# A two-layer kernel: side turns of the second layer's attention split around the next unit, the relu's bias as a bf16 product, the softmax weights turned through memory

## The chip, the cores and the metric

The program runs on one core of a Trainium2 chip. The metric is the device time of one execution in microseconds (us); the profiled execution gives the span of the core and every instruction in it. TensorE is called PE here, VectorE DVE, ScalarE ACT, GpSimd POOL, and SyncE, which issues the DMAs, SP.

## The reference, cut to what matters

The input is one sequence of 2048 tokens with 128 features. Layer 1 (windowed attention and a ternary product) is computed by the same code before and after. Layer 2 is what the change touches:

```python
xn = _layernorm(x, axis=-1)
# attention: 16 heads of 8 features over all 2048 tokens
att = softmax(einsum('blhd,bmhd->blmh', q, k) * scale, axis=2)
opt = einsum('blmh,blhd->blhd', att, v).reshape(b, l, d)   # v of the token itself
a = opt @ w_out.T + b_out
# one expert, chosen by the mean of xn
h = relu(einsum('bnh,bhf->bnf', xn, w1) + c1[:, None, :])
f = einsum('bnf,bfh->bnh', h, w2) + c2[:, None, :]
x = x + a + f
```

The second product of this attention pairs each weight with v of the same token, so that the sum of a row's weights is all that is needed: per token and head a factor, the sum of the exponentials times one over itself after the two halves have been brought to one maximum. Layer 2 therefore computes all scores, takes maxima, exponentiates, sums, and multiplies v by the factor.

## The kernel before, in words

Layer 2's attention goes over 16 units of 128 tokens. A unit has 32 halves, one for each head and each half of the 2048 keys. A half is three steps: `score_half` (L1244, two PE products into two PSUM banks, 128x1024), `max_half` (L871, one DVE reduction over 1024 columns, which writes the negated maximum into `lnm`), and `exp_half` (L580, one ACT exponential in place with the sum in `lz`). The eight PSUM banks are four slots of two banks (`BUFS = 4`), used in a ring: turn p of a unit uses slot p mod 4.

Between the halves stand four side turns, which use a slot of the same ring. `TURNS` has 36 entries, 32 halves and the side turns at positions 14 (A), 20 (C), 26 (B) and 32 (D):

```python
OTHERS = {14: "A", 20: "C", 26: "B", 32: "D"}
```

- A and B each compute two of the four chunks of the expert's hidden layer: PE `hidden` (L1347), ACT `hidden` (L672), two relus with a bias column.
- C and D multiply two chunks each by the second expert matrix: PE `expert_out` (L1355), DVE `add_ffn` (L1021), which adds the result to `x1`.
- A also carries PE `replicate` (L1335), which transposes the factors of the unit before, and DVE `weigh` (L1006), which multiplies v by them out of PSUM. B also carries PE `attn_out` (L1341) and DVE `finish` (L1014).

The factors come from `combine` (L448) on POOL: the gap of each half to the row's maximum, which DVE `row_maxima` (L998) has reduced, an exponential on ACT after the half at position 3 (`combine_exp`, L668), a product, a sum, a power of minus one (`power`, L338) and a multiplication that repeats the factors into `frep`.

Each engine runs its own list in program order and waits on semaphores. What sets the order around the change is the table `TURNS`. PE's `wait_free` (L1364) makes turn p wait until the user of the slot four turns earlier is through: the exponential for a half, the addition for C and D, the relu (and what else reads that slot) for A and B. The first unit has its own table `FIRST` (`OPENING = {22: "A", 26: "B", 28: "C", 32: "D"}`), and 16 of its halves are done while layer 1 ends. Units 1 to 15 are a loop over `TURNS`. On SP the loop body reads the rows of q for the next unit (`read_q`, L283), waits for `finish`, and stores a tile of the output (L315).

Of the kernel before, what the change touches and what calls it, by code (L numbers as in the profile page):

```python
# [26 lines left out]
OTHERS = {14: "A", 20: "C", 26: "B", 32: "D"}  # L27
# [3 lines left out]
for _p in sorted(OTHERS):  # L31
    TURNS.insert(_p, OTHERS[_p])
AT = {v: k for k, v in OTHERS.items()}
# [3 lines left out]
OPENING = {22: "A", 26: "B", 28: "C", 32: "D"}  # L37
FIRST = list(HALVES)
for _p in sorted(OPENING):
    FIRST.insert(_p, OPENING[_p])  # L40
EARLY_SLOT = [0, 1, 0, 1, 0, 1, 2, 0, 1, 2, 0, 1, 2, 0, 1, 2]
# [13 lines left out]
def two_layers(nc, x, wq, wk, wv, wo, q_norm_w, k_norm_w, ffn_w, ln_gamma, ln_beta,  # L55
# [6 lines left out]
    with ExitStack() as ctx:  # L62
# [27 lines left out]
        c1T = sb("c1T", [P, FC])  # L90
# [47 lines left out]
        optT = sb("optT", [P, P])  # L138

# [13 lines left out]

        scr_q = nc.dram_tensor("scr_q", [len(PAIRS), P, S], BF16, kind="Internal").ap()
# [37 lines left out]
        mn_ready, h_ready = sem("mn_ready"), sem("h_ready")  # L192
# [28 lines left out]
        NWA, NWB = 13, 11  # L221

# [6 lines left out]
        def _(sp_):  # L229
# [69 lines left out]
            sp_.dma_start(c1T[:], b1[bass.ds(e, 1), :].rearrange("e (p f) -> p (e f)", f=FC)).then_inc(exp_in, 16)  # L299
            sp_.dma_start(w2e, W2[bass.ds(e, 1)].rearrange("e (p f) c -> p (e f) c", f=FC)).then_inc(exp_in, 16)  # L300
# [22 lines left out]
        def _(pool):  # L323
# [124 lines left out]
            def combine(t, last=False):  # L448
# [4 lines left out]
                n = t * 5  # L453
# [8 lines left out]
                pool.wait_ge(comb, n + 2)  # L462
                pool.tensor_tensor(fT[:, 4, 0:H1], w[:, :, 0], w[:, :, 1], ALU.add).then_inc(comb, 1)
                pool.wait_ge(comb, n + 3)
                if not last:
                    power(fT[:, 5, 0:H1], fT[:, 4, 0:H1], 1, H1).then_inc(comb, 1)
                pool.wait_ge(comb, n + 4)


                pool.tensor_tensor(frep[:].rearrange("p (d h) -> p d h", d=D1),  # L470
                                   fT[:, 4:5, 0:H1].broadcast_to([P, D1, H1]),
                                   fT[:, 5:6, 0:H1].broadcast_to([P, D1, H1]), ALU.mult).then_inc(comb, 1)


            pool.wait_ge(exp_in, 64)
            pool.tensor_tensor(outb[:, 2, :], outb[:, 0, :], outb[:, 1, :], ALU.add).then_inc(biased, 1)
# [5 lines left out]
            combine(T - 1, last=True)  # L482
# [3 lines left out]
        def _(act):  # L486
# [181 lines left out]
            def combine_exp(t):  # L668
                act.wait_ge(comb, t * 5 + 1)
                act.activation(fT[:, 2, :], fT[:, 1, :], ACT.Exp).then_inc(comb_e, 1)  # L670

            def hidden(t, g):  # L672

                act.wait_ge(h_done, t * 2 + g + 1)
                if later(t):
                    act.wait_ge(ffn_done, t * 2)
                b = 2 * (AT["AB"[g]] % BUFS)
# [5 lines left out]
            def attend(t, turns, lagged):  # L683
                for p, turn in turns:
                    if isinstance(turn, tuple):
                        exp_half(t, turn, 2 * (p % BUFS))
# [12 lines left out]
        def _(dve):  # L699
# [298 lines left out]
            def row_maxima(t):  # L998

                dve.wait_ge(l_max, (t + 1) * NC)  # L1000
                if later(t):
                    dve.wait_ge(comb, t * 5)
                dve.tensor_reduce(fT[:, 0, 0:H1], lnm[:, bass.ds(t, 1), :].rearrange("p a (h s) -> p (a h) s", s=NS),
                                  AX.X, ALU.min).then_inc(mn_ready, 1)

            def weigh(t):  # L1006

                dve.wait_ge(f_done, t + 1)
                if later(t):
                    dve.wait_ge(o_done, t)  # L1010
                dve.tensor_tensor(optT[:], vT[:, tok(t)], ps[:, 2 * (AT["A"] % BUFS) + 1, 0:P], ALU.mult
                                  ).then_inc(opt_ready, 1)

            def finish(t):  # L1014

                dve.wait_ge(o_done, t + 1)
                dve.wait_ge(ffn_added, (t + 1) * 2)
                xv = x1[:, bass.ds(t, 1), :].rearrange("p a c -> p (a c)")
                dve.tensor_tensor(xv, xv, ps[:, 2 * (AT["B"] % BUFS) + 1, 0:C], ALU.add).then_inc(o_ready, 1)

            def add_ffn(t, g):  # L1021
                dve.wait_ge(ffn_done, t * 2 + g + 1)
                if g:
                    dve.wait_ge(ffn_added, t * 2 + 1)
                elif not later(t):
                    dve.wait_ge(biased, 2)
                xv = x1[:, bass.ds(t, 1), :].rearrange("p a c -> p (a c)")
                dve.tensor_tensor(xv, xv, ps[:, 2 * (AT["CD"[g]] % BUFS), 0:C], ALU.add).then_inc(ffn_added, 1)

            def maxima(t, turns, lagged):  # L1030
                for p, turn in turns:
                    if isinstance(turn, tuple):
                        max_half(t, turn, 2 * (p % BUFS))
# [12 lines left out]
            row_maxima(T - 1)  # L1046
            dve.wait_ge(comb, (T - 1) * 5 + 3)
            dve.reciprocal(fT[:, 5, 0:H1], fT[:, 4, 0:H1]).then_inc(comb, 1)
            weigh(T - 1)
            finish(T - 1)  # L1050
# [3 lines left out]
        def _(pe):  # L1054
# [280 lines left out]
            def replicate(t):  # L1335


                pe.wait_ge(comb, t * 5 + 5)
                pe.transpose(ps[:, 2 * (AT["A"] % BUFS) + 1, 0:P], frep[:], ident[:]).then_inc(f_done, 1)

            def attn_out(t):  # L1341

                pe.wait_ge(opt_ready, t + 1)
                pe.matmul(ps[:, 2 * (AT["B"] % BUFS) + 1, 0:C], optT[:], w_outT[:], start=True, stop=True
                          ).then_inc(o_done, 1)

            def hidden(t, g):  # L1347

                for n in range(2):
                    f = 2 * g + n  # L1350
                    last = pe.matmul(ps[:, 2 * (AT["AB"[g]] % BUFS), n * P:(n + 1) * P], w1e[:, f:FF:FC],  # L1351
                                     xn1T[:, tok(t)], start=True, stop=True)
                last.then_inc(h_done, 1)

            def expert_out(t, g):  # L1355

                pe.wait_ge(h_ready, t * 2 + g + 1)
                for n in range(2):
                    f = 2 * g + n
                    last = pe.matmul(ps[:, 2 * (AT["CD"[g]] % BUFS), 0:C], hT[:, f, :], w2e[:, f, :],  # L1360
                                     start=(n == 0), stop=(n == 1))
                last.then_inc(ffn_done, 1)

            def wait_free(p, t, turns, lagged):  # L1364

                q, s, lg = p - BUFS, t, lagged
# [9 lines left out]
                if q < 0:  # L1376
                    q, s, lg = q + len(TURNS), t - 1, True
                user = turns[q]
                if isinstance(user, tuple):
                    pe.wait_ge(l_slots, s * NC + (HALVES.index(user) + 1))  # L1380
                elif user in "CD":
                    pe.wait_ge(ffn_added, s * 2 + (1 + "CD".index(user)))
                else:
                    pe.wait_ge(h_ready, s * 2 + (1 + "AB".index(user)))
                    if lg:
                        pe.wait_ge(opt_ready if user == "A" else o_ready, s)

            def attend(t, turns, lagged):
                first = turns is FIRST
                for p, turn in enumerate(turns):  # L1390
                    if first and p < EARLY:
                        continue
                    b = 2 * (p % BUFS)
                    wait_free(p, t, turns, lagged)
# [11 lines left out]
                    if turn == "A" and lagged:  # L1406
# [57 lines left out]
```

## Time and profile before

| what | value |
|---|---|
| median of 3 runs | 855.53 us (855.4 to 857.05) |
| the profiled execution's own time | 855.98 us |
| its span | 854.2 us |
| loop over units 1 to 15 | about 287 to 847 us of the span |
| DVE busy | 93% |
| ACT busy | 92% |
| PE busy | 72% |
| POOL busy | 22% |

The page gives for each engine the busy time and its share. A pipelined engine's instructions overlap by a little, so that for a row of like instructions the distance from start to start is the cost, not the duration of one. A piece of the timeline gives the start, the busy time and the count of like instructions in a row, and in brackets the idle time ahead with what ended it.

### The profile page before, as it was taken

The page shows a single profiled execution, that of the slowest core. Times are in us where ns is not written, and L with a number is a line of the kernel's source. Part 1 is how long each engine was busy: PE and PEld are TensorE (multiplying, and loading weights), DVE is VectorE, ACT ScalarE, POOL GpSimd, SP SyncE. Part 2 cuts the span into 40 slices and gives each one's busy share as a digit, 9 for nine tenths or more (in the row PEclk, how much of TensorE's full clock was granted, in tenths as well). Part 3 has the DMA queues.
Part 4 walks back from the last instruction along what each step waited for, and adds up shares of the span by engine and source line. Part 5 has one row for each costly group of instructions (what it writes and reads, how often), then busy time and mean ns, then how long its engine had stood idle before and what let it go on. Part 6 is the DMA issues. An engine that isn't in the chain of part 4 may idle for free.

```text
span 854.2 us, 14081 instructions
## 1 busy us (share of the span) xinstructions
PE 611.1 (72%) x3259; PEld 310.1 (36%) x3259; DVE 790.7 (93%) x1553; ACT 781.9 (92%) x1848; POOL 190.9 (22%) x249
## 2 busy tenths in 40 slices
PE   4779999999876576666657666665756666576664
PEld 4668888888742121211212121121212112121211
DVE  6788878888879999999999999999999999999996
ACT  3687888788779999999999999999999999999997
POOL 4724544554442101011010101001010101101010
PEclk9999999999985555555555555555555555555555
DMA  6000111111212000000000000000000000000000
GB/s 179 2 1 21 25 33 37 35 23 34 51 41 56 10 13 9 21 0 21 3 18 12 9 21 0 21 3 18 12 9 21 0 21 3 19 12 9 21 0 6
DMA packets 61632, 18.28 MB, mean 21 GB/s; under 512 B 54695, under 2 KB 61228, under 8 KB 61484
## 3 DMA queue, kind: packets, MB, share of 16 engines
q1 hardware_dynamic: 61612, 18.05, 8.8%
q8 instruction: 8, 0.13, 0.1%
q14 instruction: 12, 0.10, 0.0%
HBM read 10.70 MB, written 4.19 MB: 17 GB/s over the span
## 4 chain that ended last, share of the span: by engine, by line
ACT 37%; issue 27%; PE 23%; DVE 10%; SPq 1%; DMA 1%; ACTq 1%; POOL 0%; DVEq 0%; POOLq 0%
ACT ps L586 34%; DVE lnm L875 5%; PE ps L1177 4%; PE ps L1196 4%; PE ps L1225 4%; PE ps L1208 3%; PE ps L1241 3%; ACT xkT L680 2%; PE ps L1317 2%; PE ps L1247 1%; ACT sp L567 1%; DVE yTs L737 1%; PE ps L1181 1%; PE ps L1182 1%; DVE st L709 1%
## 5 line engine op out<-in xcount | busy, mean ns | idle before, releaser
L875 DVE TENSOR_REDUCE lnm<-ps 128x1024 f32 (+1 forms) x512 | 586.9, 1216 | 4.4 <-PE ps L1247 4.3
L586 ACT ACTIVATE ps<-ps,lnm 128x1024 f32<-128x1024 f32 x512 | 557.5, 1091 | 7.5 <-DVE lnm L875 4.0
L1247 PE MATMUL ps<-kst,xnT 48*128 48x512 bf16 x1024 | 302.7, 602 | 177.9 <-ACT ps L586 171.4
L1247 PEld LDWEIGHTS ps<-kst,xnT 48*128 48x128 bf16 x1024 | 52.1, 101 | 409.0 <-ACT ps L586 379.3
L457 POOL TENSOR_TENSOR fT<-fT,lnm 128x32 f32<-128x32 f32 x16 | 3.9, 246 | 466.2 <-ACT ps L586 466.2
L586 ACT ACTIVATION_READ_ACCUMULATOR ps<-ps,lnm (+1 forms) x512 | 102.1, 199 | 0.0
L567 ACT ACTIVATE sp<-sp,z 128x128 f32<-128x128 f32 x256 | 98.8, 393 | 0.5 <-DVE z L833 0.5
L423 POOL TENSOR_TENSOR sp<-sp,z 128x512 f32<-128x512 f32 x64 | 65.3, 1041 | 103.3 <-DVE z L863 103.3
L833 DVE CUSTOM_DVE_ANT_0 sp<-ps,biasm 128x128 f32<-128x128 f32 x240 | 53.2, 287 | 9.0 <-PE ps L1196 7.4
L1360 PE MATMUL ps<-xkT 128*128 128x128 f32 x128 | 39.1, 461 | 15.4 <-ACT ps L586 15.4
L567 ACT ACTIVATION_READ_ACCUMULATOR sp<-sp,z 128x1 f32 x256 | 49.4, 193 | 0.0
L340 POOL TENSOR_TENSOR fT<-fT,cst 128x16 f32<-128x16 f32 x15 | 43.6, 2908 | 1.2
L1360 PEld LDWEIGHTS ps<-xkT 128*128 128x128 f32 x128 | 29.7, 323 | 31.5 <-ACT ps L586 31.1
L1351 PE MATMUL ps<-xn1T,xkT 128*128 (+1 forms) x128 | 36.8, 443 | 0.5 <-ACT ps L586 0.5
L1196 PE MATMUL ps<-ks,qs 64*128 64x128 f32 x512 | 36.9, 284 | 0.3 <-DVE ks L911 0.2
L1225 PE MATMUL ps<-pTs,vs 128*64 128x256 f32 x256 | 34.7, 390 | 2.2 <-ACT pTs L488 1.0
L1177 PE MATMUL ps<-xqf,wqT 128*128 (+1 forms) x256 | 32.6, 281 | 3.8 <-DVE yTs L737 1.6
L1208 PE MATMUL ps<-ident,sp 128*128 128x128 f32 x256 | 34.8, 278 | 0.0
L1196 PEld LDWEIGHTS ps<-ks,qs 64*128 64x128 f32 x512 | 31.1, 187 | 5.7 <-issue 5.7
L1351 PEld LDWEIGHTS ps<-xn1T,xkT 128*128 128x128 f32 x128 | 32.6, 327 | 1.5 <-ACT ps L586 1.0
L1177 PEld LDWEIGHTS ps<-xqf,wqT 128*128 128x128 f32 x256 | 29.8, 191 | 7.1 <-issue 7.1
L1241 PEld LDWEIGHTS ps<-woT,yTs 128*128 128x128 f32 x256 | 30.9, 192 | 1.6 <-issue 0.9
(163 smaller groups left out, 640.4 us busy)
## 6 DMA issues: line engine op xcount, KB each, us to landing
xnT<-scr_q SPq DMA_DIRECT2D x64, 96.0 KB, 2.4
kst<-parts SPq DMA_DIRECT2D x96, 32.0 KB
scr_q<-parts SPq DMA_DIRECT2D x16, 96.0 KB, 2.0
xs<-in_L_attn_x SPq DMA_DIRECT2D x4, 256.0 KB, 3.2
biasm<-in_alibi SPq DMA_DIRECT2D x1, 1024.0 KB, 5.5
scr_q<-parts SPq DMA_DIRECT2D x16, 64.0 KB, 1.8
out<-x SPq DMA_DIRECT2D x16, 64.0 KB, 1.6
pTs<-in_L_attn_wq SPq DMA_DIRECT2D x4, 128.0 KB
```

The costliest lines, as they stand in the source:

```text
L423: pool.tensor_tensor(sp[:, u, hs, :], sp[:, u, hs, :], z0[:, u, 2, hs].unsqueeze(2).broadcast_to([P, 4, P]), ALU.mult).then_inc(probs_read ...
L567: last = act.activation(sp[:, u, s, :], sp[:, u, s, :], ACT.Exp, bias=z0[:, u, 0, s:s + 1], scale=1.0 if isinstance(t, int) and t == 0 els ...
L586: act.activation(bank(b, 2), bank(b, 2), ACT.Exp, bias=col(lnm), accum_out=col(lz)).then_inc(l_slots, 1)
L875: dve.tensor_reduce(lnm[:, bass.ds(t, 1), i:i + 1].rearrange("p a b -> p (a b)"), bank(b, 2), AX.X, ALU.max, negate=True).then_inc(l_max, 1)
L1177: last = pe.matmul(qv[:, j // 4, j % 4 // 2, j % 2], wqT[:, j, :], xqT[:, tok(t)], start=True, stop=True)
L1196: last = pe.matmul(ps[:, 2 * h + r, (2 * b + a) * P:(2 * b + a + 1) * P], qs[rr, u, 4 * h + 2 * a + b, :], ks[rr, u, h, b, :], start=True, ...
L1208: last = pe.transpose(ps[:, 4 + r, s * P:(s + 1) * P], sp[:, u, 8 * h + 4 * r + s, :], ident[:])
L1225: last = pe.matmul(ps[r * HD:(r + 1) * HD, 6, b * 256:(b + 1) * 256], vs[:, u, b, g * HD:(g + 1) * HD], pTs[:, h, 4 * r + 2 * b:4 * r + 2 ...
L1241: pe.matmul(ps[:, b, 0:C], yTs[:, u, j, :], woT[:, j, :], start=(j == 0), stop=False)
L1247: last = pe.matmul(ps[:, b + n, :], qst[r:r + ROWS, h, :], kst[r:r + ROWS, c, h, :], start=True, stop=True)
L1351: last = pe.matmul(ps[:, 2 * (AT["AB"[g]] % BUFS), n * P:(n + 1) * P], w1e[:, f:FF:FC], xn1T[:, tok(t)], start=True, stop=True)
L1360: last = pe.matmul(ps[:, 2 * (AT["CD"[g]] % BUFS), 0:C], hT[:, f, :], w2e[:, f, :], start=(n == 0), stop=(n == 1))
```

## The change

What it does:

- The unit still has 36 turns and the ring four slots. The side turns stand at 10 (C), 16 (A), 24 (D) and 30 (B). C and D of a unit now work on the hidden layer of the unit before.
- A and B: PE `hidden` starts with one bf16 product of 12 rows (the bias in three bf16 parts, `c1k`, against a table of ones, `sel`), 256 columns wide, which puts the bias into PSUM; then the product of the first chunk; the second chunk's product comes after the next turn's scores. ACT does one relu of 256 columns with no bias operand, after the exponential of the next turn.
- C: `expert_out` for chunks 0 and 1, and DVE `add_expert`. D: `expert_out` for chunks 2 and 3, whose bank stays open; after the next turn's scores PE adds `attn_out` into the same bank, and DVE `finish` adds the sum of both to `x1` after the next turn's maximum.
- DVE `row_maxima` and `weigh` are gone from the loop. POOL takes two differences and a minimum with zero in place of the row maximum; it multiplies the factors at 128x16 into `fcol`; SP writes `fcol` transposed to memory (`scr_f`), waits, and reads it back repeated over 128 partitions (`frow`); POOL multiplies v by it (128x128).
- The first unit's table has only A (22) and B (29). After the loop come `expert_out` for all chunks of the last unit and its factors, computed by DVE.
- The parts of the bias and the table of ones are made by POOL once, and three DMAs place the parts, before the first A.

```diff
-OTHERS = {14: "A", 20: "C", 26: "B", 32: "D"}
+LAGGED = {10: "C", 16: "A", 24: "D", 30: "B"}
-OPENING = {22: "A", 26: "B", 28: "C", 32: "D"}
+OPENING = {22: "A", 29: "B"}
+SHIFT = len(FIRST) % BUFS
...
+            sp_.wait_ge(c1_step, 4)
+            for j in range(3):
+                sp_.dma_start(c1k[j * FC:(j + 1) * FC, :], c1p[:, j, :]).then_inc(c1_in, 16)
             with sp_.Fori(1, T) as t:
...
                 read_q(t, 1)
+                sp_.wait_ge(comb, t * 7)
+                sp_.dma_start(scr_f.rearrange("h n -> n h"), fcol[:],
+                              allow_slow_non_contiguous=True).then_inc(f_out, 16)
+                sp_.wait_ge(f_out, t * 16)
+                sp_.dma_start(frow[:], scr_f.unsqueeze(0).broadcast_to([D1, H1, P])).then_inc(f_in, 16)
                 sp_.wait_ge(o_ready, t)
...
                 pool.wait_ge(l_slots, (t + 1) * NC)
-                pool.wait_ge(mn_ready, t + 1)
-                pool.tensor_tensor(d, fT[:, 0, 0:H1].unsqueeze(2).broadcast_to([P, H1, NS]), m,
-                                   ALU.subtract).then_inc(comb, 1)
+                pool.tensor_tensor(d[:, :, 0], m[:, :, 1], m[:, :, 0], ALU.subtract).then_inc(comb, 1)
+                pool.tensor_tensor(d[:, :, 1], m[:, :, 0], m[:, :, 1], ALU.subtract).then_inc(comb, 1)
+                pool.wait_ge(comb, n + 2)
+                pool.tensor_scalar(fT[:, 1, :], fT[:, 1, :], 0.0, None, ALU.min).then_inc(comb, 1)
...
+                pool.tensor_tensor(fcol[:], fT[:, 4, 0:H1], fT[:, 5, 0:H1], ALU.mult).then_inc(comb, 1)
+            def weigh(t):
+                pool.wait_ge(f_in, (t + 1) * 16)
+                pool.tensor_tensor(optT[:], vT[:, tok(t)], frow[:], ALU.mult).then_inc(opt_ready, 1)
...
-            def hidden(t, g):
+            def hidden(t, g, b):
                 act.wait_ge(h_done, t * 2 + g + 1)
...
-                for n in range(2):
-                    f = 2 * g + n
-                    last = act.activation(hT[:, f, :], ps[:, b, n * P:(n + 1) * P], ACT.Relu, bias=c1T[:, f:f + 1])
-                last.then_inc(h_ready, 1)
+                act.activation(hT[:, 2 * g:2 * g + 2, :].rearrange("p a b -> p (a b)"), ps[:, b, 0:2 * P], ACT.Relu
+                               ).then_inc(h_ready, 1)
...
-                    if turn in ("A", "B"):
-                        hidden(t, "AB".index(turn))
+                    former = order[p - 1] if p > 0 else None
+                    if former in ("A", "B"):
+                        hidden(t, "AB".index(former), 2 * slot(t, p - 1))
...
-                    if lagged and p == 1:
-                        row_maxima(t - 1)
-                    if lagged and turn == "A":
-                        weigh(t - 1)
-                    if lagged and turn == "B":
-                        finish(t - 1)
-                    if turn in ("C", "D"):
-                        add_ffn(t, "CD".index(turn))
+                    if turn == "C":
+                        add_expert(t - 1, b)
+                    if p > 0 and TURNS[p - 1] == "D" and lagged:
+                        finish(t - 1, 2 * slot(t, p - 1))
...
+                if n == 0:
+                    pe.matmul(ps[:, b, 0:2 * P], c1k[:], sel[:, 2 * g:2 * g + 2, :].rearrange("p a b -> p (a b)"),
+                              start=True, stop=False)
+                f = 2 * g + n
+                last = pe.matmul(ps[:, b, n * P:(n + 1) * P], w1e[:, f * P:(f + 1) * P],
+                                 xn1T[:, tok(t)], start=False, stop=(n == 1))
...
                     if turn in ("A", "B"):
-                        hidden(t, "AB".index(turn))
-                    if turn in ("C", "D"):
-                        expert_out(t, "CD".index(turn))
+                        hidden(t, "AB".index(turn), b, 0)
+                    if p > 0 and turns[p - 1] in ("A", "B"):
+                        hidden(t, "AB".index(turns[p - 1]), 2 * slot(t, p - 1), 1)
+                    if turn == "C":
+                        expert_out(t - 1, (0,), b, True)
+                    if turn == "D":
+                        expert_out(t - 1, (1,), b, False)
+                    if p > 0 and turns[p - 1] == "D":
+                        attn_out(t - 1, 2 * slot(t, p - 1))
```

How the tables order the engines at the places that the prediction speaks of. First PE at turn A in the loop (`ps<-kst,xnT` are the scores of a half). Before:

```order
L1247 MATMUL ps<-kst,xnT 128x512 x2
L1380 REGISTER_ALU
L1338 ISA
L1339 MATMUL ps<-ident,frep 128x128
L1351 ISA
L1351 MATMUL ps<-xn1T,xkT 128x128 x2
L1380 REGISTER_ALU
L1247 MATMUL ps<-kst,xnT 128x512 x2
```

In the change:

```order
L1413 MATMUL ps<-sel,c1k 128x256
L1416 ISA
L1416 MATMUL ps<-xn1T,xkT 128x128
L1447 REGISTER_ALU
L1309 MATMUL ps<-kst,xnT 128x512 x2
L1416 MATMUL ps<-xn1T,xkT 128x128
L1447 REGISTER_ALU
L1309 MATMUL ps<-kst,xnT 128x512 x2
```

The transposition is gone, the bias product is new, and one of the two hidden products has moved behind the next scores.

ACT at the same turn, before (one exponential stands at each end):

```order
L586 ACTIVATE ps,lz<-ps,lnm 128x1024
L674 ISA
L680 ACTIVATE xkT<-ps,c1T 128x128 x2
L584 REGISTER_ALU
L586 ISA
L586 ACTIVATE ps,lz<-ps,lnm 128x1024
```

In the change:

```order
L644 ACTIVATE ps,lz<-ps,lnm 128x1024
L732 ISA
L734 REGISTER_ALU
L735 ACTIVATE xkT<-ps 128x256
L642 REGISTER_ALU
L644 ISA
L644 ACTIVATE ps,lz<-ps,lnm 128x1024
```

Two relus became one; the exponential ahead of it was that of turn 13, the last before A, and is now that of turn 17, the first after A.

SP's loop body, before (rows of q, output):

```order
L308 ISA
L286 ISA
L286 DMA xnT<-scr_q 48x8x128 x2
L286 ISA
L286 DMA xnT<-scr_q 48x8x128 x2
L315 ISA
L315 DMA out<-x 128x128
```

In the change:

```order
L305 DMA xnT<-scr_q 48x8x128 x2
L305 ISA
L305 DMA xnT<-scr_q 48x8x128 x2
L337 REGISTER_ALU
L338 DMA scr_f<-fcol 128x16x1
L340 REGISTER_ALU
L341 DMA frow<-scr_f 128x1x128
L343 ISA
L343 DMA out<-x 128x128
```

The write of the factors, element by element, and their read stand between the second read of q and the store.

## Rows read from the trace of the kernel before

**Rows 1.** The page, part 1: busy us, share and count by engine.
```profile
PE 611.1 (72%) x3259; PEld 310.1 (36%) x3259; DVE 790.7 (93%) x1553; ACT 781.9 (92%) x1848; POOL 190.9 (22%) x249
```

**Rows 2.** The chain that ended last, two pieces one unit apart: start, us, what.
```profile
404.08 2.24 ACT ps L586 x4
...
441.54 2.25 ACT ps L586 x4
```

**Rows 3.** Timeline of DVE, one unit: start, us, what, idle ahead and its releaser.
```profile
412.94 0.28 DVE L1011 TENSOR_TENSOR optT<-vT,ps 128x128 f32<-128x128 f32 x1
413.23 5.75 DVE L875 TENSOR_REDUCE lnm<-ps 128x1024 f32 x5
418.89 0.28 DVE L1028 TENSOR_TENSOR x<-x,ps 128x128 f32 x1
419.09 5.74 DVE L875 TENSOR_REDUCE lnm<-ps 128x1024 f32 x5
424.75 0.28 DVE L1019 TENSOR_TENSOR x<-x,ps 128x128 f32 x1
425.22 5.75 DVE L875 TENSOR_REDUCE lnm<-ps 128x1024 f32 x5 [0.19 <-PE ps L1247]
...
436.74 0.18 DVE L1003 TENSOR_REDUCE fT<-lnm 128x16 f32 x1
```

**Rows 4.** Timeline, ACT and PE's weight loads around A and behind C.
```profile
414.27 0.62 ACT L680 ACTIVATE xkT<-ps,c1T 128x128 f32<-128x128 f32 x2
...
414.94 0.11 PEld L1247 LDWEIGHTS ps<-kst,xnT 48*128 48x128 bf16 x2 [0.41 <-ACT xkT L680]
...
420.44 1.09 ACT L586 ACTIVATE ps<-ps,lnm 128x1024 f32<-128x1024 f32 x1
```

**Rows 5.** Timeline of PE at C.
```profile
417.13 1.22 PE L1360 MATMUL ps<-xkT 128*128 128x128 f32 x4 [0.49 <-ACT ps L586]
418.29 0.61 PE L1247 MATMUL ps<-kst,xnT 48*128 48x512 bf16 x2
```

**Rows 6.** Timeline of the first unit, from its turn 16 to the loop.
```profile
262.56 1.57 SPq L274 DMA_DIRECT2D scr_q<-parts  x3
...
267.23 8.00 DVE L875 TENSOR_REDUCE lnm<-ps 128x1 f32<-128x1024 f32 x7
...
269.73 1.30 PE L1351 MATMUL ps<-xn1T,xkT 128*128 128x128 f32 x4 [0.52 <-ACT ps L586]
...
274.90 0.61 PE L1247 MATMUL ps<-kst,xnT 48*128 48x512 bf16 x2
275.55 1.23 DVE L875 TENSOR_REDUCE lnm<-ps 128x1 f32<-128x1024 f32 x1 [0.32 <-PE ps L1247]
...
286.90 0.17 DVE L1003 TENSOR_REDUCE fT<-lnm 128x16 f32 x1
```

**Rows 7.** Timeline of ACT in layer 1: two copies out of PSUM, 256 columns, no bias operand.
```profile
38.60 0.39 ACT L605 ACTIVATE vs<-ps 128x256 f32<-128x256 f32 x1 [2.79 <-PE ps L1182]
38.88 0.36 ACT L606 ACTIVATE vs<-ps 64x256 f32<-64x256 f32 x1
```

**Rows 8.** Timeline of ACT and POOL, the factors of a unit; groups by line, one of POOL.
```profile
440.43 0.22 ACT L670 ACTIVATE fT<-fT 128x32 f32<-128x32 f32 x1
...
441.43 2.91 POOL L340 TENSOR_TENSOR fT<-fT,cst 128x16 f32<-128x16 f32 x1
...
L470 POOL TENSOR_TENSOR frep<-fT 128x128 f32<-128x128 f32 x16 | 7.2, 453 | 1.6 <-DVE fT L1048 0.4
```

**Rows 9.** The page, parts 3 and 6: the DMA queue, and an issue with its us to landing.
```profile
q1 hardware_dynamic: 61612, 18.05, 8.8%
...
xnT<-scr_q SPq DMA_DIRECT2D x64, 96.0 KB, 2.4
```

**Rows 10.** Timeline of the end: the last exponential's sum, the transposition of the factors.
```profile
847.76 0.19 ACT L586 ACTIVATION_READ_ACCUMULATOR ps<-ps,lnm  x1
...
850.18 0.45 PE L1339 MATMUL ps<-ident,frep 128*128 128x128 f32 x1 [5.16 <-POOL frep L470]
```

More of the change, by code:

```diff
@@ L138, in two_layers @@
         optT = sb("optT", [P, P])
+        fcol = sb("fcol", [P, H1])
+        frow = sb("frow", [P, P])
         wq_nat = pTs[:].rearrange("p a b c -> p (a b) c")[:, 0:CH, :]
@@ L221, in two_layers, with slot, turn_bank @@
         NWA, NWB = 13, 11
+        def slot(t, p):
+            return p % BUFS if isinstance(t, int) and t == 0 else (p + SHIFT) % BUFS
+        def turn_bank(name):
+            return 2 * ((TURNS.index(name) + SHIFT) % BUFS)
         def x1_bank(t):
@@ L465, in combine @@
[L465 to L472, printed above, removed]
+                pool.wait_ge(comb, n + 5)
+                power(fT[:, 5, 0:H1], fT[:, 4, 0:H1], 1, H1).then_inc(comb, 1)
@@ L481, in _ @@
                 combine(t)
-            combine(T - 1, last=True)
+                weigh(t)
         @block.scalar
@@ L1014, in finish, with weigh_last, add_expert @@
-            def finish(t):
+            def weigh_last(b):
+                dve.wait_ge(f_done, 1)
+                dve.wait_ge(o_done, T - 1)
+                dve.tensor_tensor(optT[:], vT[:, tok(T - 1)], ps[:, b + 1, 0:P], ALU.mult).then_inc(last_opt, 1)
+            def add_expert(t, b):
+                dve.wait_ge(ffn_done, t * 2 + 1)
+                dve.wait_ge(biased, 2)
+                xv = x1[:, bass.ds(t, 1), :].rearrange("p a c -> p (a c)")
+                dve.tensor_tensor(xv, xv, ps[:, b, 0:C], ALU.add).then_inc(ffn_added, 1)
@@ L1016, in finish @@
+            def finish(t, b):
                 dve.wait_ge(o_done, t + 1)
-                dve.wait_ge(ffn_added, (t + 1) * 2)
+                if not (isinstance(t, int) and t == T - 1):
+                    dve.wait_ge(ffn_added, t + 1)
                 xv = x1[:, bass.ds(t, 1), :].rearrange("p a c -> p (a c)")
[L1019 to L1028, printed above, removed]
+                dve.tensor_tensor(xv, xv, ps[:, b, 0:C], ALU.add).then_inc(o_ready, 1)
@@ L1332, in _ @@
             tiles(pe, step, 2)
[L1335 to L1366, printed above, removed]
+            def replicate(t, b):
+                pe.wait_ge(comb, t * 7 + 7)
+                pe.transpose(ps[:, b + 1, 0:P], frep[:], ident[:]).then_inc(f_done, 1)
@@ new lines, in attn_out, with hidden @@
+            def attn_out(t, b):
+                if isinstance(t, int) and t == T - 1:
+                    pe.wait_ge(last_opt, 1)
+                else:
+                    pe.wait_ge(opt_ready, t + 1)
+                pe.matmul(ps[:, b, 0:C], optT[:], w_outT[:], start=False, stop=True).then_inc(o_done, 1)
+            def hidden(t, g, b, n):
+                if n == 0:
[4 more added lines that the diff above has]
+                                 xn1T[:, tok(t)], start=False, stop=(n == 1))
+                if n == 1:
+                    last.then_inc(h_done, 1)
@@ new lines, in expert_out, with wait_free @@
+            def expert_out(t, gs, b, whole):
+                for g in gs:
+                    pe.wait_ge(h_ready, t * 2 + g + 1)
+                    for n in range(2):
+                        f = 2 * g + n
+                        last = pe.matmul(ps[:, b, 0:C], hT[:, f, :], w2e[:, f, :],
+                                         start=(f == 2 * gs[0]), stop=(whole and f == 2 * g + 1))
+                    last.then_inc(ffn_done, 1)
+            def wait_free(p, t, turns):
+                q = p - BUFS
@@ L1376, in wait_free @@
                 if q < 0:
[L1377 to L1382, printed above, removed]
[L1383 to L1386 removed]
+                    pe.wait_ge(l_slots, t * NC + (q + 1))
+                elif isinstance(turns[q], tuple):
+                    pe.wait_ge(l_slots, t * NC + (HALVES.index(turns[q]) + 1))
+                elif turns[q] == "C":
+                    pe.wait_ge(ffn_added, t)
+                elif turns[q] == "D":
+                    pe.wait_ge(o_ready, t)
+                else:
+                    pe.wait_ge(h_ready, t * 2 + (1 + "AB".index(turns[q])))
             def attend(t, turns, lagged):
@@ L1392, in attend @@
                         continue
-                    b = 2 * (p % BUFS)
-                    wait_free(p, t, turns, lagged)
+                    b = 2 * slot(t, p)
+                    wait_free(p, t, turns)
                     if isinstance(turn, tuple):
```

116 lines of the change are left out of this document (77 added, 39 removed).

## The prediction

> **What bounds the kernel now.** I read the page's busy shares first: DVE 93%, ACT 92%, PE 72%, POOL 22% [rows 1]. DVE and ACT are too close for a share to decide, so I took one unit of the loop. The chain of waits shows its length: the same piece recurs after 441.54 - 404.08 = 37.46 us [rows 2], and 15 units are 562 of the 854 us. The reader is to see in DVE's timeline [rows 3] that it never rests but once: five maxima take 418.89 - 413.23 = 5.66 us, 1.132 from start to start, and 32 of them 36.22. What is left, 1.24 us, is all side work: the weighing 413.23 - 412.94 = 0.29, two additions of 0.20 (418.89 to 419.09), `finish` with the one wait for PE 0.47 (424.75 to 425.22), and some 0.08 for the row maximum. ACT needs less: 32 exponentials of 1.09, four relus at some 0.25 each and the small exponential, about 36.0 of 37.46; it follows DVE, and the exponential starts 420.44 - 419.09 = 1.35 us after the start of its maximum [rows 3, 4]. So DVE's list is the bound, and each us that leaves it is worth a us, as long as the ring of four slots keeps it fed.
>
> **DVE's list after the change.** Row maximum (0.08) and weighing (0.29) leave, three passes over `x1` (C, D, B) with their wait, 0.87, become two of 0.20: 36.22 + 0.40 = 36.62 if DVE never waits. That would be 0.84 less per unit.
>
> **What the ring gives back.** The relu of A now comes after the exponential of the turn behind A, and its slot is free only then, for turn 20. Counted from the start of the maximum of turn 17: its exponential starts at 1.35 and takes 1.09, the relu starts at 2.44. Two relus took 0.62 [rows 4]; one of 256 columns with no bias operand I take as the copy of 256 columns, 0.39 [rows 7], being nearest in shape, operand and source. End at 2.83. PE's weight load followed the relu's end, 414.27 + 0.62 = 414.89, by 0.05 [rows 4], so at 2.88; from the start of PE's pair to the maximum that waited for it, 275.55 - 274.90 = 0.65 [rows 6]. Turn 20's maximum can begin at 3.53; DVE is through with turns 17 to 19 after 3 x 1.132 = 3.40. Wait: 0.13 for A, and the same for B, 0.26 per unit. Bounds: none, if the relu's cost were the 0.28 between the two copies' starts [rows 7]; 0.36 each with the 0.62 of the pair as it is now.
>
> At D, DVE has no addition ahead of the next maximum any more. PE's expert products hold the scores back by 418.29 - 417.13 = 1.16 [rows 5]; the maximum could start 0.65 after 418.29, at 418.94, where DVE was free at 418.89 [rows 3]: 0.05 per unit (bounds 0 and 0.2). At C the addition still covers it. `attn_out` runs under the maximum of turn 25 and costs nothing. At A, PE's block shrinks (no transposition, one hidden product behind the next scores), so turn 17 is not late; the moved product ends about when turn 18's scores may start, so a slip there would only shorten the wait at 20.
>
> Unit after: 36.62 + 0.26 + 0.05 = 36.93, 0.53 less; **15 units: -8.0 us** (bounds: -12.6 with no waits, +1.2 with 0.36 twice and 0.2).
>
> **ACT** after: 34.9 + two relus of about 0.28 + 0.12 = 35.6, not a bound.
>
> **The way through memory** lies beside the maxima as long as it is in time. It starts at the small exponential (440.43), whose place in the unit stays; POOL's differences and minimum ahead of it (three passes of about 0.25 for the one of before) have three halves' time. POOL's power ends 441.43 + 2.91 = 444.34 [rows 8], 3.9 after, and `fcol` is ready at 4.3. `attn_out` at turn 25 comes: turn 3's exponential to turn 17's is 12 halves and one addition, 13.8, less 1.1 for the start; from there turn 20's exponential starts 3.7 later, its slot is PE's after 1.3, the expert products take 1.2, turn 25's scores 0.6: 19.4 or a little more after the small exponential. The multiplication is 0.45 [rows 8], some 0.2 for hand-overs. The read back has 128 packets; I give it the 2.4 of the reads of q [rows 9]. What is left for the write is 19.4 - 4.3 - 2.4 - 0.7 = 12.0 us. It has 2048 elements, 128 for each of 16 DMA engines. A packet took 8.8% x 854 x 16 / 61612 = 19.5 ns in the mean [rows 9]: 2.4 + 2.5 = 4.9 us, in time by 7. SP waits meanwhile, with the store and the next read of q behind it; both are wanted only at turn 25 and later. Cost 0.
>
> The Trainium skill, "DMA: Bandwidth & Descriptors", Rules for kernel authors, says that a strided last dimension lowers to one descriptor per element; no row here shows such a transfer. The same section of the Trainium skill puts a plain DMA with a rearranged pattern at a 19-fold difference against a hardware transposition and warns off it; were that to be applied to the 2.4 us, it would be some 46 us, and every unit 34 us late, over 500 us in all (an estimate from that page of the Trainium skill). The sum goes by the packets.
>
> **The first unit.** From 267.23 to 286.90 DVE does 16 maxima [rows 6], 18.11; the other 1.56 are additions and waits at A to D. With A and B alone 0.26 remain: **-1.3** (bounds -1.6, 0). New is PE's wait for the bias parts: SP issues them after the last writes, which are issued by 262.56 + 1.57 = 264.13 and land some 2.4 later, 266.5; three issues at 1.57 / 3 = 0.52, the last landing at about 270.0, beside A's 269.73. A's shorter block takes that up: 0, at worst 1 us once.
>
> **The end.** From the last exponential's sum (847.95) to the transposition (850.18) pass 2.23 [rows 10], with POOL and DVE in turn. After: small exponential 0.3, three short DVE passes at about 0.2 to 0.25 (the row maximum's 0.18 [rows 3] and a wait), the repeated product 0.3: some 1.3. **-1.0** (bounds -1.5, +0.5). The expert's products fit beside.
>
> **Sum.** -8.0 - 1.3 - 1.0 = -10.3 on the profiled execution's 855.98: 845.7. The median shown stands 0.45 lower: **845.2 us**.
>
> **Rivals.**
> - The slot comes back late. For it: the relu moved a full exponential later, and the row of now is 0.62. With 0.36 at A and at B a unit is 36.22 + 0.40 + 0.72 + 0.05 = 37.39, 0.07 less: -1.0, first unit -0.8, end -1.0: 852.7. Against: 256 columns took 0.39. Chance 0.13.
> - The factors come late, slower than before. One mechanism: PE waits for `opt_ready` at turn 25, with all scores queued behind it. It decides at (12.0 - 2.4) / 128 = 75 ns per element, four times the mean packet; each us beyond costs 15. At 95 ns the write is 14.6, 2.6 late, +39 - 10.3: about 884 us. For: packets of 4 bytes, scattered, not shown here; against: 7 us of slack at the mean, whose packets are of 293 bytes (18.05 MB / 61612) [rows 9]. The rule of the Trainium skill quoted above ("DMA: Bandwidth & Descriptors") is this case at its strongest. Chance 0.12.
> - DVE never waits: relu and hand-overs short. 36.62 per unit: -12.6 - 1.5 - 1.0: 840.5. Chance 0.12.
> - No change (gain on DVE given back by waits that I don't see, in a ring with a turn fewer of slack): 855. Chance 0.04.
>
> **How the numbers follow.** The forecast has 0.59. Its own bounds, with the first two good rivals beside, make the range 841.0 to 852.8; outside are the late factors, no change and the far end of the third. A measurement here can tell about 0.2%, 1.7 us, from no change. Faster by more than that: forecast, the late slot and the waitless case, 0.84; within: 0.04; slower: 0.12.
>
> **What would show it.** DVE's timeline with 1.13 from maximum to maximum, two additions per unit, idle pieces of 0.1 to 0.2 at turns 20 and 34 released by PE, whose own loads there are released by the relu's line; a unit of 36.9 us in the chain; relu rows near 380 ns. Right for the memory way: the write's landing under 12 us and no wait of PE for POOL's multiplication. Wrong: relu waits above 0.3, a PE wait at `attn_out`, maxima further apart than 1.13 in rows with no idle time, or units as short as 36.6.

## The result, and the profile after

The changed kernel takes 849.62 us in the median of 6 runs (848.37 to 850.86), against 856.12 (855.40 to 857.05, 6 runs) of the kernel before beside it: ratio 0.9918, 95% interval 0.9906 to 0.9931, 6.5 us faster. The profiled execution took 848.52 us, 7.46 less than the one of before; 845.7, 10.3 less, had been worked out for it.

The busy shares have hardly moved [rows 1]:

```profile
PE 625.0 (74%) x3276; PEld 311.1 (37%) x3276; DVE 787.2 (93%) x1510; ACT 775.8 (92%) x1816; POOL 202.9 (24%) x297
```

The chain of waits gives the unit, two pieces one unit apart (start, us, what):

```profile
401.27 2.25 ACT ps L644 x4
...
438.42 2.24 ACT ps L644 x4
```

438.42 - 401.27 = 37.15 us against 37.46 [rows 2]; over the loop the distance is 37.14. The forecast was 36.93. DVE's timeline around the side turns, taken in narrow windows so that each maximum has its row:

```profile
405.61 0.27 DVE L1067 TENSOR_TENSOR x<-x,ps 128x128 f32 x1
405.81 1.21 DVE L933 TENSOR_REDUCE lnm<-ps 128x1024 f32 x1
...
411.47 1.21 DVE L933 TENSOR_REDUCE lnm<-ps 128x1024 f32 x1
412.70 1.23 DVE L933 TENSOR_REDUCE lnm<-ps 128x1024 f32 x1
413.84 1.21 DVE L933 TENSOR_REDUCE lnm<-ps 128x1024 f32 x1
415.10 1.23 DVE L933 TENSOR_REDUCE lnm<-ps 128x1024 f32 x1
...
418.50 1.21 DVE L933 TENSOR_REDUCE lnm<-ps 128x1024 f32 x1
419.69 1.23 DVE L933 TENSOR_REDUCE lnm<-ps 128x1024 f32 x1
420.83 0.28 DVE L1075 TENSOR_TENSOR x<-x,ps 128x128 f32 x1
421.02 1.22 DVE L933 TENSOR_REDUCE lnm<-ps 128x1024 f32 x1
```

Two additions of 0.20 and 0.19 are left of DVE's side work, as the change says. No row has a bracket with idle time, and yet DVE waits. From start to start a maximum costs 1.13 us, but turn 18 begins 1.23 after 17 (412.70), turn 20 begins 1.26 after 19 (415.10), turn 25 begins 1.19 after 23 (419.69). Two rows in sequence overlap by 0.08 (1.21 - 1.13), so that waits of 0.10 and 0.13 leave only 0.02 and 0.05 between the rows, and one of 0.05 leaves nothing: the distances between starts show them. With the same at B (0.09 at turn 32, 0.13 at 34) the waits sum to some 0.5 us: 32 x 1.131 + 0.39 + 0.5 = 37.1.

The same stretch on ACT and PE:

```profile
411.95 0.61 PE L1309 MATMUL ps<-kst,xnT 48*128 48x512 bf16 x2
412.82 1.09 ACT L644 ACTIVATE ps<-ps,lnm 128x1024 f32<-128x1024 f32 x1
413.92 0.38 ACT L735 ACTIVATE xkT<-ps 128x256 f32<-128x256 f32 x1
414.35 0.20 PEld L1309 LDWEIGHTS ps<-kst,xnT 48*128 48x128 bf16 x4 [1.30 <-ACT xkT L735]
```

The steps from the maximum of turn 17 came as worked out, but for the last: exponential at 1.35, relu at 2.45, its end at 2.83 (0.38 for the 256 columns), PE's load at 2.88. Then the maximum at 415.10 - 414.35 = 0.75, not 0.65.

The way through memory, as the timelines of SP, POOL and PE show it:

```profile
404.42 0.39 SPq L338 DMA_DIRECT2D scr_f<-fcol  x1
414.77 0.62 SPq L341 DMA_DIRECT2D frow<-scr_f  x1
...
417.48 0.45 POOL L504 TENSOR_TENSOR optT<-vT,frow 128x128 f32<-128x128 f32 x1 [13.09 <-DMA frow<-scr_f]
...
419.48 0.80 PE L1408 MATMUL ps<-w_outT,optT 128*128 128x128 f32 x2
```

And the write among the DMA issues (count, KB each, median us to landing):

```profile
scr_f<-fcol SPq DMA_DIRECT2D x15, 8.0 KB, 10.4
```

The write lands after 10.4 us in the median, where 4.9 had been estimated. `optT` is ready at 417.93 and used at 419.48, 1.5 us to spare out of the 7 that had been counted on.

The first unit and the end (DVE's maximum of the first unit's turn 18 and, 16 halves on, that of the loop's turn 2; ACT and PE at the end):

```profile
266.93 1.21 DVE L933 TENSOR_REDUCE lnm<-ps 128x1 f32<-128x1024 f32 x1
...
285.14 1.21 DVE L933 TENSOR_REDUCE lnm<-ps 128x1024 f32 x1
...
841.23 0.19 ACT L644 ACTIVATION_READ_ACCUMULATOR ps<-ps,lnm  x1
...
842.73 0.45 PE L1400 MATMUL ps<-ident,frep 128*128 128x128 f32 x1 [2.58 <-DVE frep L1108]
```

16 maxima take 18.21 us against 19.67 [rows 6], 1.46 less (1.3 expected). From the last sum (841.42) to the transposition pass 1.31 us against 2.23 [rows 10], 0.92 less (1.0 expected). With 15 x 0.32 = 4.8 for the loop this makes 7.2 of the 7.46.

### The profile page after: what moved, and what is told of

Its sections match the earlier page's. It is cut to its first block, busy times and chain, and to the rows that moved or that the text cites. A ratio compares the mean times of both kernels' runs of the same rounds, so it can differ in the third digit from the quotient of the medians.

```text
span 846.7 us, 14028 instructions
## 1 busy us (share of the span) xinstructions
PE 625.0 (74%) x3276; PEld 311.1 (37%) x3276; DVE 787.2 (93%) x1510; ACT 775.8 (92%) x1816; POOL 202.9 (24%) x297
## 4 chain that ended last, share of the span: by engine, by line
ACT 34%; issue 27%; PE 23%; DVE 12%; SPq 1%; ACTq 1%; DMA 1%; DVEq 0%; POOL 0%
ACT ps L644 32%; DVE lnm L933 7%; PE ps L1239 4%; PE ps L1258 4%; PE ps L1287 4%; PE ps L1270 3%; PE ps L1303 3%; PE ps L1379 2%; PE ps L1309 1%; ACT sp L625 1%; DVE yTs L795 1%; PE ps L1243 1%; PE ps L1244 1%; DVE st L767 1%; PE ps L1370 0%
## 5 line engine op out<-in xcount | busy, mean ns | idle before, releaser
L1309 PE MATMUL ps<-kst,xnT 48*128 48x512 bf16 x1024 | 297.5, 604 | 154.3 <-ACT ps L644 121.4
L485 POOL TENSOR_TENSOR fT<-lnm 128x16 f32 x15 | 3.3, 217 | 230.6 <-ACT ps L644 230.6
L504 POOL TENSOR_TENSOR optT<-vT,frow 128x128 f32<-128x128 f32 x15 | 6.8, 454 | 195.4 <-DMA frow<-scr_f 195.4
L1416 PE MATMUL ps<-xn1T,xkT 128*128 (+1 forms) x128 | 50.9, 501 | 0.0
```

The source lines that it names most:

```text
L1309: last = pe.matmul(ps[:, b + n, :], qst[r:r + ROWS, h, :], kst[r:r + ROWS, c, h, :], start=True, stop=True)
L1416: last = pe.matmul(ps[:, b, n * P:(n + 1) * P], w1e[:, f * P:(f + 1) * P], xn1T[:, tok(t)], start=False, stop=(n == 1))
```

## The experiments

All are edits of the kernel after, timed beside the kernel before. Units are read as the distance of one POOL addition to the next unit's. e6, e7 and e12 were run once each.

### The relu ahead of the exponential: e1_relu_first

```diff
                     b = 2 * slot(t, p)
+                    former = order[p - 1] if p > 0 else None
+                    if former in ("A", "B"):
+                        hidden(t, "AB".index(former), 2 * slot(t, p - 1))
                     if isinstance(turn, tuple):
                         exp_half(t, turn, b)
...
-                    former = order[p - 1] if p > 0 else None
-                    if former in ("A", "B"):
-                        hidden(t, "AB".index(former), 2 * slot(t, p - 1))
```

> Edit: ACT does the relu of A and B ahead of the next turn's exponential instead of behind it. Theory (the ring's slot comes back late): the slot of A is free an exponential (1.09 us) earlier, so that VectorE's waits at turns 20 and 34 (0.13 us each) go; the waits at turns 18 and 32 (0.10, scores behind the second hidden product) and at D (0.06) stay. A unit of 36.84 us in place of 37.14, 4.5 us less in all: about 844 to 845 us, ratio to the kernel before about 0.986. Rival (the chain over the exponential decides, and the relu's 0.28 us only moves in front of it): unit unchanged at 37.1 or longer, ratio 0.992 or above.

Measured: 847.19 us, ratio 0.9885 (0.9864 to 0.9907). The undisturbed units are 36.89 long, 36.84 expected. The maxima of turns 19 and 20:

```profile
414.79 1.21 DVE L933 TENSOR_REDUCE lnm<-ps 128x1024 f32 x1
...
415.93 1.22 DVE L933 TENSOR_REDUCE lnm<-ps 128x1024 f32 x1
```

415.93 - 414.79 = 1.14 in place of 1.26: the wait at turn 20 is gone, and likewise the one at 34. But three of fourteen units stand out, with 37.00, 37.39 and 37.21, and the waits for the attention product name another releaser than in the kernel after:

```profile
PEld ps L1408 <- POOL optT L504: 6.5, 12, 1.0
```

(total us, times, longest; in the kernel after the same line reads:)

```profile
PEld ps L1408 <- issue: 6.5, 15, 0.4
```

Here the write landed after 11.6 us in the median, and PE waited for POOL. The late factors, one of the rivals of the prediction, appear once the unit is shorter; see e11 below.

### Two relus in place of one: e2_two_relus

```diff
-                act.activation(hT[:, 2 * g:2 * g + 2, :].rearrange("p a b -> p (a b)"), ps[:, b, 0:2 * P], ACT.Relu
-                               ).then_inc(h_ready, 1)
+                for n in range(2):
+                    last = act.activation(hT[:, 2 * g + n, :], ps[:, b, n * P:(n + 1) * P], ACT.Relu,
+                                          bias=cst[:, 3:4])
+                last.then_inc(h_ready, 1)
```

> Edit: two relus of 128 columns with a bias operand (of zeros) in place of one of 256 without; PE's products unchanged. Theory (the relu's end frees the slot): 0.62 in place of 0.38 us, so the waits at turns 20 and 34 grow by 0.24 each, unit 37.62, 7.2 us more, about 857 us, ratio about 1.000. Rival (the waits are PE's own and the relu is covered): unit 37.1 to 37.2, ratio 0.992.

Measured: 858.42 us, ratio 1.0014 (1.0004 to 1.0024). The chain, two pieces one unit apart, and the maximum of turn 20:

```profile
404.96 2.25 ACT ps L644 x4
...
442.59 2.24 ACT ps L644 x4
```

```profile
419.03 1.22 DVE L935 TENSOR_REDUCE lnm<-ps 128x1024 f32 x1 [0.29 <-PE ps L1311]
```

37.63 a unit, 0.49 more; 37.62 was expected. So the end of the relu is what turn 20 waits for, and each of its 0.24 us is paid in full. One relu without a bias operand in place of two with one is worth 0.49 x 15 = 7.3 us: without it the whole change would have brought nothing. What the bias operand costs of this and what the second instruction, the run does not separate.

### The loops written out: e3_unrolled

```diff
-            with dve.Fori(1, T) as t:
+            for t in range(1, T):
                 maxima(t, list(enumerate(TURNS)), True)
```

The same on ACT and PE.

> Edit: the loops over units 1 to 15 on PE, VectorE and ScalarE are written out. Theory (each hand-over between engines costs 0.10 us more inside a loop, where addresses and counts come from registers: 0.75 against 0.65 us from PE's start to the maximum, 1.35 against 1.26 from the maximum to the exponential): the waits at turns 18, 20, 25, 32 and 34 shrink from 0.52 us in sum to about 0.1; unit 36.7, 6.7 us less, about 842 to 843 us, ratio about 0.984. Rival (the 0.10 comes from elsewhere, such as the fp32 products ahead): unit stays near 37.1, ratio 0.992; or fetching the longer program costs time.

Measured: 844.02 us, ratio 0.9846 (0.9827 to 0.9865); unit 36.69 (36.7 expected) but for two of 36.95 and 37.19. The write landed after 11.4 us in the median here, and PE waited for POOL's product up to 1.1 us. At A, PE's load of turn 20 and its maximum:

```profile
413.47 0.13 PEld L1309 LDWEIGHTS ps<-kst,xnT 48*128 48x128 bf16 x4 [1.30 <-ACT xkT L735]
...
414.13 1.23 DVE L933 TENSOR_REDUCE lnm<-ps 128x1 f32<-128x1024 f32 x1
```

414.13 - 413.47 = 0.66 in place of 0.75, with the same products on PE. The extra 0.10 of a hand-over belongs to the loop. Which part of the loop's code costs it (the address of the result from a register, or the count to wait for) these runs don't separate.

### DVE's work put back as ballast: e4_dve_ballast

```diff
+                    if lagged and p == 1:
...
+                        dve.tensor_reduce(bal[:], lnm[:, bass.ds(t - 1, 1), :].rearrange("p a (h s) -> p (a h) s", s=NS),
+                                          AX.X, ALU.min).then_inc(ballast, 1)
+                    if lagged and turn == "A":
+                        dve.tensor_tensor(bal2[:], vT[:, tok(t - 1)], ident[:], ALU.mult).then_inc(ballast, 1)
```

> Edit: VectorE does again what left it, as ballast whose result nobody reads: a minimum over the unit's maxima behind turn 1 and a product of 128x128 at turn A. Theory (VectorE's list is the bound): the minimum adds 0.09, the product 0.29, of which 0.10 falls into the wait at turn 18; 0.28 per unit, 4 us in all, ratio about 0.996 to 0.997. Rival (the ring is the bound, VectorE has slack): under 0.1 per unit, ratio 0.992.

Measured: 854.75 us, ratio 0.9970 (0.9960 to 0.9981), unit 37.44, 0.30 more. The product and the maximum of turn 17, and the maximum of turn 20:

```profile
414.05 0.28 DVE L1091 TENSOR_TENSOR bal<-vT,ident 128x128 f32<-128x128 f32 x1
414.25 1.21 DVE L936 TENSOR_REDUCE lnm<-ps 128x1024 f32 x1
...
417.89 1.22 DVE L936 TENSOR_REDUCE lnm<-ps 128x1024 f32 x1 [0.16 <-PE ps L1319]
```

DVE's list is the bound: the two instructions cost 0.30 x 15 = 4.5 us of the loop. But the 0.28 expected was reached by luck. The product costs 414.25 - 414.05 = 0.20, not 0.29, and no part of it falls into the wait at turn 18. From turn 17 to turn 20 pass 417.89 - 414.25 = 3.64 us against 3.63 (415.10 - 411.47) without ballast: the ring's wait of 0.23 stays whole and stands at turn 20 alone.

Where the kernel before had 0.29 from the weighing to the next maximum [rows 3], 0.09 was therefore a wait for PE. Its scores for that maximum:

```profile
412.47 0.61 PE L1247 MATMUL ps<-kst,xnT 48*128 48x512 bf16 x2
```

The maximum began at 413.23, 0.76 later, as in the other places in the loop where it waits for PE.

### Both hidden products in one turn: e5_unsplit

On top of e1_relu_first:

```diff
-                if n == 0:
-                    pe.matmul(ps[:, b, 0:2 * P], c1k[:], ...
-                f = 2 * g + n
+                pe.matmul(ps[:, b, 0:2 * P], c1k[:], ...
+                for n in range(2):
+                    f = 2 * g + n
...
-                    if p > 0 and turns[p - 1] in ("A", "B"):
-                        hidden(t, "AB".index(turns[p - 1]), 2 * slot(t, p - 1), 1)
```

> Edit: on top of the relu ahead of the exponential (e1_relu_first), both hidden products stand in turn A (and B) again, not one of them behind the next turn's scores. Theory (PE's block ahead of the scores of turn 17 sets when its maximum can start): the block is 0.33 + 1.16 us in place of 1.13, so the maxima of turns 17 and 31 wait 0.32 each in place of 0.10 at turns 18 and 32; unit 36.89 + 0.44 = 37.33, about 6.6 us more than e1_relu_first, ratio about 0.996. Rival (a full slot stands ready and hides the block): unit 36.9, ratio 0.9885.

Measured: 852.97 us, ratio 0.9945 (0.9928 to 0.9962), unit 37.30, 0.41 more than e1_relu_first. The maximum of turn 17:

```profile
414.07 1.23 DVE L933 TENSOR_REDUCE lnm<-ps 128x1024 f32 x1 [0.24 <-PE ps L1309]
```

The split is worth what PE's shorter block saves, some 6 us over the loop.

### What the write costs: e6_half_write, e7_late_write, e12_spread_write

In e6 half of the elements are written, and the factors of heads 8 to 15 are left out. In e7 half as many elements again are written. In e12 the same number is written spread out, and rows of a weight matrix are read back in place of the factors:

```diff
-                sp_.dma_start(scr_f.rearrange("h n -> n h"), fcol[:],
+                sp_.dma_start(scr_f[0:H1 // 2].rearrange("h n -> n h"), fcol[:, 0:H1 // 2],
...
-                sp_.dma_start(frow[:], scr_f.unsqueeze(0).broadcast_to([D1, H1, P])).then_inc(f_in, 16)
+                sp_.dma_start(frow[:], scr_f[0:H1 // 2].unsqueeze(0).broadcast_to([2 * D1, H1 // 2, P])).then_inc(f_in, 16)
```

> Edit: only the factors of the first 8 heads are written transposed (1024 elements in place of 2048) and read back twice; the factors of heads 8 to 15 are left out, the result is another. Theory (the write's time is per element): landing near 2 + (11 - 2) / 2 = 6.5 us in place of 10.4 to 11.6; all units 37.14, no unit stretched. Rival (a fixed latency of a write to memory): landing stays above 9 us.

```diff
+                sp_.dma_start(scr_g.rearrange("h n -> n h"), fcol[:, 0:H1 // 2],
+                              allow_slow_non_contiguous=True).then_inc(f_out, 16)
-                sp_.wait_ge(f_out, t * 16)
+                sp_.wait_ge(f_out, t * 32)
```

> Edit: a second transposed write of 8 heads into an unused table follows the first and is waited for too (3072 elements in all). Theory (the way through memory has about 1.5 us left, then every us is a us per unit): both land after about 15.5 to 16.5 us, 3.5 to 4 beyond what is left; unit about 40.5 to 41.5, PE's attention product waits for GpSimd, in all 50 to 65 us slower than the kernel after: 900 to 915 us. Rival (the wait is covered by full slots): under 5 us slower.

```diff
+        scr_s = nc.dram_tensor("scr_s", [H1, P, 16], F32, kind="Internal").ap()
...
-                sp_.dma_start(scr_f.rearrange("h n -> n h"), fcol[:],
+                sp_.dma_start(scr_s.rearrange("h n k -> n h k")[:, :, 0], fcol[:],
...
-                sp_.dma_start(frow[:], scr_f.unsqueeze(0).broadcast_to([D1, H1, P])).then_inc(f_in, 16)
+                sp_.dma_start(frow[:], wq[0:H1, :].unsqueeze(0).broadcast_to([D1, H1, P])).then_inc(f_in, 16)
```

> Edit: the same 2048 elements are written to a table in which each has 64 bytes of its own (16 elements apart); what is read back is 16 rows of a weight matrix, so the factors are left out and the result is another. Theory (the write lands late because many small writes meet in the same piece of memory): landing falls from 10.4 to 11.6 us to under 6 us. Rival (2048 writes to memory drain at their own rate wherever they go): landing stays at 10 us or above.

The issues of the three (queue, count, KB, median us to landing), first e6, then e7, then e12:

```profile
scr_f<-fcol SPq DMA_DIRECT2D x15, 4.0 KB, 9.7
```

```profile
scr_f<-fcol SPq DMA_DIRECT2D x15, 8.0 KB, 12.1
scr_g<-fcol SPq DMA_DIRECT2D x15, 4.0 KB, 17.4
```

```profile
scr_s<-fcol SPq DMA_DIRECT2D x15, 8.0 KB, 4.4
```

Half the elements land after 9.7 us where 6.5 had been expected, hardly sooner than all: a price per element does not hold. Spread to 64 bytes each, all 2048 land after 4.4. e6 took 850.54 us and e12 848.54, with units of 37.14 as in the kernel after, since the write was in time there already. Before e12 ran, the queue's view of the kernel after over the 11 us from 404 on had pointed there (a digit is the busy share of 0.275 us in tenths):

```profile
DMA  0000067774000000000000000000000000000000
GB/s 0 0 0 0 0 6 7 7 7 4 0 0 0 0 0 0 0 0 0 0 0 0 0 0 0 0 0 0 0 0 0 0 0 0 0 0 0 0 0 0
DMA packets 2064, 0.01 MB, mean 1 GB/s; under 512 B 2064, under 2 KB 2064, under 8 KB 2064
```

The engines are through with all 2064 packets by about 406.8, 2.4 us after the issue and some 1.4 after the first packet; the estimate gave the packets 2.5. The landing is reported at about 414.7. In the 8 us between, the view shows no packet, and most of them go when neighbouring elements no longer lie side by side. So it is the dense placing that costs. That writes to one piece of memory hold each other up would explain it, but e12 also spreads the table over 16 times the memory: which of the two helps, and of what size such a piece would be, no run tells.

e7 took 950.75 us, more than the 900 to 915 expected, since the two writes took longer together (17.4 us). The price per us late holds: with 0.5 between the issues the landing came some 7.5 us later than the kernel after's, the read took some 0.8 more in the mean, 1.5 were to spare, which makes 6.8 a unit; the spans differ by (949.0 - 846.7) / 15 = 6.8. DVE at the end of one such wait:

```profile
405.91 0.29 DVE L1078 TENSOR_TENSOR x<-x,ps 128x128 f32 x1 [6.61 <-PE ps L1411]
```

### The small exponential earlier: e9_early_exp, e11_looped_all

```diff
-                    if lagged and p == 3:
+                    if lagged and p == 1:
                         combine_exp(t - 1)
```

> Edit: ScalarE's small exponential of the factors stands behind the exponential of turn 1 in place of turn 3, so that the way through memory begins 2.2 us earlier. Theory (in some runs and units the transposed write lands late, 11 us and more, and stretches a unit): unit 37.14 with no unit stretched, the median falls by 0 to 1.5 us against the kernel after, 848.3 to 849.5, and runs lie closer together; ratio 0.990 to 0.992. Rival (the scatter is from elsewhere): median and scatter as with the kernel after (848.4 to 850.9).

Measured: 850.05 us (848.60 to 850.99), ratio 0.9917 (0.9904 to 0.9930), unit 37.14. Nothing is gained, and the scatter stays: in the kernel after the write was in time. The kernel before scatters as much (855.4 to 858.7 beside it). Where the scatter of some 2 us comes from was not tested, but in the two profiled executions, 850.03 us here and 848.52 in the kernel after, the difference of 1.5 stands ahead of the loop. The maximum of the loop's turn 2 began at 285.14 there and here at:

```profile
286.60 1.22 DVE L933 TENSOR_REDUCE lnm<-ps 128x1024 f32 x1
```

In front of it the granted TensorE clock differs. The five us from 235 on, first the kernel after, then e9 (span; busy us of PE, PEld, DVE, ACT, POOL; clock; DMA):

```profile
235.00:240.00 5.00, 4.46 (x38) 3.36 (x36) 4.53 (x10) 5.00 (x20) 4.71 (x6) 1.00 0.03 7
235.00:240.00 5.00, 5.00 (x30) 4.15 (x30) 3.06 (x6) 3.93 (x18) 3.41 (x5) 0.66 0.03 7
```

The clock was 1.00 of full speed in the one and 0.66 in the other. The profiled execution of the kernel before has 1.00 there too, so that this is no part of the 7.46 us.

e11 is this edit on top of e1_relu_first.

> Edit: as before it, but with the loops kept: relu ahead of the exponential and small exponential behind turn 1. Theory: unit 36.89 without the stretched units that e1_relu_first showed (37.00 to 37.39 in four of fourteen, 0.9 us in sum): 846 us, ratio about 0.9875. Rival (the stretched units come from elsewhere): as e1_relu_first, 847.2, ratio 0.9885.

Measured: 846.08 us, ratio 0.9879 (0.9862 to 0.9895). All fourteen units are 36.88 to 36.90: the stretched ones of e1_relu_first were the late write's. The intervals of the two overlap; the rows settle it, not the times.

### All together: e10_all

e3_unrolled, e1_relu_first and e9_early_exp in one.

> Edit: three together on the kernel after: loops of PE, VectorE and ScalarE written out, relu ahead of the exponential, small exponential behind turn 1. Theory: with the short hand-overs and the early slot no wait is left at turns 18, 20, 32 and 34 and no unit is stretched by the late write: unit 36.6 to 36.65 against 36.69 with the loops written out alone, some 1 to 2 us less than e3_unrolled, 842 to 843 us, ratio about 0.983. It would be the fastest version. Rival (VectorE's own list of 36.6 plus unseen costs): as e3_unrolled, 844, ratio 0.9846.

Measured: 842.55 us (841.36 to 842.84), ratio 0.9829 (0.9814 to 0.9843), the lowest median of all versions; its interval overlaps that of e3, and the unit (36.60 against 36.69) tells the two apart. In the loop the chain holds DVE alone; one unit of it, pieces under 2 us left out:

```profile
714.12 18.95 DVE lnm L933 x17
733.27 2.34 DVE lnm L933 x2
735.81 13.45 DVE lnm L933 x12
750.71 18.95 DVE lnm L933 x17
```

750.71 - 714.12 = 36.59, and 32 x 1.131 + 0.39 = 36.58: no wait is left, and further gain in this stage must come from DVE's own list, 36.2 of it maxima.

## Why the prediction came out as it did

- **DVE's list as the bound, and what leaves it.** The bound was right: e4 puts 0.29 of work back and the unit grows by 0.30. The 0.84 less if DVE never waits is borne out by e10, 36.59 against 37.46. But of the 0.29 read as weighing only 0.20 was DVE's work; the other 0.09 was a wait for PE, which left because PE's block at A shrank.
- **The ring.** The mechanism was right, the size not: this is the step that failed, and it leaves 6.5 us of a forecast gain of 10.3. I took 0.65 us from PE's start to the waiting maximum from a row of the first unit [rows 6]. That code is written out; in the loop the hand-over is 0.75, as e3 shows by removing the loop. The one wait of the loop before would have said it: its pair had started at 424.47, the maximum at 425.22. With 0.75 the wait at turn 20, counted from turn 17, is 0.23 in place of 0.13. A and B measured 0.23 and 0.22 as sums of two waits (18 and 20, 32 and 34), 0.45 for 0.26.
- **The wait at D** measured 0.05, as forecast, by luck. The hand-over was 0.10 too short here as well, but PE's scores after the expert products came earlier in DVE's time than before. They started 418.94 - 418.50 = 0.44 after the start of the maximum ahead of the waiting one, against 418.29 - 417.76 = 0.53 in the kernel before (417.76 is 418.89 - 1.13 [rows 3, 5]):

```profile
418.94 0.61 PE L1309 MATMUL ps<-kst,xnT 48*128 48x512 bf16 x2
```

- **The slip at turn 18** was said to shorten only the wait at turn 20. So it did: 0.10 and 0.13 make the 0.23, and e4 shows the same 0.23 at turn 20 alone. It matters once the relu is early, for then it is the wait that stays (e1).
- **The loop's sum.** -8.0 forecast, -4.8 measured; 0.21 us a unit too little, 0.2 of it from A and B. The first unit (-1.3, measured -1.46) and the end (-1.0, measured -0.92) held.
- **The relu.** 0.39 from the copies of layer 1 [rows 7] measured 0.38, and the pair's 0.62 was the price of the rival "the slot comes back late". e2 is that rival, built, and is no faster than the kernel before. Its unit is 37.63 where the rival's sum had 37.39, as the same hand-over was missing there.
- **The way through memory.** "In time by 7" was wrong, and cost 0 came true by luck: landing 10.4 for 4.9, and 1.5 us left. The rival of the late factors, too, was priced per element, which e6 and e12 do not bear out. A mean packet price [rows 9] says how long the engines are busy, not when a write of scattered words has landed. With a unit 0.25 to 0.45 shorter and a landing after 11.4 to 11.6 the rival began to bite (e1, e3).
- The Trainium skill, "DMA: Bandwidth & Descriptors", Rules for kernel authors, has a strided last dimension lower to one descriptor per element; the trace agrees, with 2064 packets for 2048 elements. Its 19-fold price of a rearranged pattern against a hardware transposition has no counterpart here, as no such transposition was run; the write took 10.4 us where the reads of q took 2.4, some four times.

## What to carry to other kernels

Where one engine is the bound by a ring of buffers, price a side job by when its slot comes back, not by its busy time: here 0.24 us of relu on an engine with time to spare cost 0.24 us of the whole, twice a unit (e2), and putting the relu ahead of one exponential took away what the ring still waited there, 0.13 twice a unit (e1). Take the hand-over of a step from a row in the same kind of code, loop or written out, and read waits from distances between starts, since rows that overlap hide them. A scattered write to memory must be timed by its landing before slack is counted on.

## What the runs showed of the hardware that I had not expected

- A hand-over from PE to DVE cost some 0.10 us more inside a loop than in written-out code: 0.75 against 0.65 to 0.66 us. Writing three loops out took 0.45 us off a unit of 37.14.
- A write of 2048 words of 4 bytes, transposed into a dense table, had its packets taken in 2.4 us and landed after 10.4 to 11.6 in the median of a run; half as many words landed after 9.7; the same words 64 bytes apart after 4.4.
